# Two conditional bodies on TensorE change places

### What does this kernel compute?

```python
    def _L1_ffn_ref(x, gate_w, up_w, down_w, gate_scale, up_scale, down_scale):
        HIDDEN = 512
        INTER = 1376
        BATCH, SEQ = (2, 256)
        ...
        gate = jnp.einsum('bsh,ih->bsi', x, gate_w) * gate_scale
        up = jnp.einsum('bsh,ih->bsi', x, up_w) * up_scale
        inter = jax.nn.silu(gate) * up
        out = jnp.einsum('bsi,hi->bsh', inter, down_w) * down_scale
        return out
...
    x = _layernorm(x + _L1_ffn_ref(x, ...), axis=-1)
```

### What was edited?

The two conditional bodies stand in the other order. Their contents and their conditions are the same.

```diff
                 down(1, lambda t: None, w_lo)
 
+            with pe.If(lo_parts == 0):
+                feed_forward1(False)
             with pe.If(lo_parts != 0):
                 feed_forward1(True)
-            with pe.If(lo_parts == 0):
-                feed_forward1(False)
```

### Where does the old version spend its time?

The page is one execution under the profiler, slowest core; times in us unless marked ns, Lnnn a source line. Parts: engine busy times, 40 slices in busy tenths (PEclk is TensorE's granted clock), DMA queues, the critical chain, the costliest instruction groups (busy, mean ns, idle before and its releaser), DMA issues.

```text
span 573.3 us, 9060 instructions
## 1 busy us (share of the span) xinstructions
PE 549.3 (96%) x3575; PEld 437.1 (76%) x3576; DVE 312.9 (55%) x462; ACT 200.9 (35%) x342; POOL 328.4 (57%) x324
## 2 busy tenths in 40 slices
PE   9999989999999999999999997999996899999996
PEld 6766656788888888888888885888885678888884
DVE  5776746653554544330015678889996455544075
ACT  1477654232222222220000016668887243333000
POOL 2266401118996676576678684466565259977511
PEclk9999999999999999999999998999997999999998
DMA  8212100014446342112123124222230013322112
GB/s 281 106 55 57 38 1 2 1 35 170 145 152 196 112 127 70 43 45 67 38 77 91 54 93 100 67 57 57 65 86 20 1 37 95 106 74 66 47 55 91
DMA packets 24699, 44.12 MB, mean 77 GB/s; under 512 B 2513, under 2 KB 5842, under 8 KB 24658
## 3 DMA queue, kind: packets, MB, share of 16 engines
q1 hardware_dynamic: 20000, 34.44, 20.8%
q10 hardware_dynamic: 4658, 9.11, 4.8%
HBM read 37.25 MB, written 2.10 MB: 69 GB/s over the span
## 4 chain that ended last, share of the span: by engine, by line
PE 68%; issue 14%; POOL 12%; ACT 4%; DVE 2%; POOLq 0%; DVEq 0%; ACTq 0%
PE banks L498 20%; PE banks L500 19%; PE banks L502 14%; PE banks L609 3%; PE banks L567 2%; PE banks L589 2%; POOL z L375 2%; PE banks L516 2%; POOL ring L487 2%; POOL vs L382 2%; POOL cT L373 2%; POOL rstd L357 2%; POOL ring L483 1%; ACT vbd L1058 1%; PE banks L648 1%
## 5 line engine op out<-in xcount | busy, mean ns | idle before, releaser
L498 PE MATMUL banks<-xh,ring 128*128 128x512 f32 x400 | 159.1, 398 | 3.8 <-issue 3.4
L500 PE MATMUL banks<-xl,ring 128*128 128x512 f32 x400 | 157.2, 393 | 0.0
L487 POOL TENSOR_TENSOR ring<-raw,ring 128x512 fp32r<-128x512 f32 x75 | 100.2, 1336 | 5.9
L498 PEld LDWEIGHTS banks<-xh,ring 128*128 128x128 f32 x400 | 76.2, 190 | 20.5 <-issue 4.0
L500 PEld LDWEIGHTS banks<-xl,ring 128*128 128x128 f32 x400 | 76.1, 190 | 16.2 <-issue 0.5
L502 PE MATMUL banks<-xh,ring 128*128 128x512 f32 x224 | 87.2, 389 | 0.0
L483 POOL TENSOR_TENSOR ring<-raw,uscale 128x512 fp32r<-128x512 f32 x42 | 45.0, 1073 | 64.9 <-PE banks L502 51.7
L498 PE MATMUL banks<-ring,hid 128*128 128x512 f32 x184 | 71.8, 390 | 0.0
L502 PE MATMUL banks<-ring,hid 128*128 128x512 f32 x184 | 71.6, 389 | 0.0
L983 ACT CAST hid<-hf 128x512 fp32r<-128x512 f32 x46 | 28.5, 620 | 111.6 <-DVE hf L1240 74.8
L357 POOL TENSOR_TENSOR rstd<-mv,half 128x1 f32<-128x1 f32 x32 | 19.3, 603 | 80.4 <-DVE mv L1216 79.5
(11 more groups left out here) (138 smaller groups left out, 916.8 us busy)
## 6 DMA issues: line engine op xcount, KB each, us to landing
raw<-units SPq DMA_DIRECT2D x87, 256.0 KB, 2.7
scan<-units ACTq DMA_DIRECT2D x8, 1024.0 KB, 6.2
kbd<-kT SPq DMA_DIRECT2D x32, 128.0 KB, 2.4
x_tok<-x SPq DMA_DIRECT2D x1, 2048.0 KB, 10.7
out<-x_tok SPq DMA_DIRECT2D x8, 256.0 KB, 2.0
xT<-xT SPq DMA_DIRECT2D x4, 256.0 KB, 5.2
xT<-xT SPq DMA_DIRECT2D x2, 512.0 KB, 6.3
bias<-b SPq DMA_DIRECT2D x1, 768.0 KB, 4.0
```

The costliest lines, as they stand in the source:

```text
L487: nc.gpsimd.tensor_tensor(lo, w, hi.bitcast(F32), ALU.subtract).then_inc(w_ready, 1)
L498: nc.tensor.matmul(psum, sh, mh, start=first, stop=False)
L500: mm = nc.tensor.matmul(psum, sh, ml, start=False, stop=last and sl is None)
```

### What were the times without the change?

| what | before |
|---|---|
| median of 3 runs | 574.43 us (572.91 to 574.53) |
| the profiled execution: own time / span | 575.31 us / 573.3 us |
| busy: TensorE matmuls / VectorE / ScalarE / GpSimd | 549.3 / 312.9 / 200.9 / 328.4 us |
| TensorE's waits for `x_tok`, the only ones after 437.97 us | 3.9 us in 2, longest 2.3 us |

### Did it help?

Change in run time: -0.82%.

The changed kernel takes 569.24 us (median of 13 runs, 568.84 to 570.3); in the same comparison the kernel before took 574.43 us (13 runs, 570.4 to 576.71). The ratio is 0.9918, with a 95% interval of 0.9896 to 0.994. The profiled execution took 568.98 us, its span is 567.0 us, against 575.31 and 573.3 us before. In both the time stands 2.0 us above the span.

A forecast was written before the change was run, and what follows sets the result against it. TensorE was taken to set the time where the change acts: 2.9 us of gap plus 2.8 us of slow clock, less about 0.5 us, gives 5.2 us off 574.4 us: 569.2 us, range 567.8 to 573.0 us.

The forecast's parts named there:

- the idle time is the price of the jump: Between attention's last small products and the second feed-forward, TensorE's 3.41 us idle was read as the taken jump's price.
- the executed body behind the test would be entered at little cost: At the second feed-forward, TensorE should fall through into the executed body, with 0.5 us of the gap remaining.
- The rival: Entering a body after any test costs as much as the jump; time stays 574.4 us; within 0.3% had chance 0.13.
- the slow clock costs 2.8 us more and goes with the gap: Behind the gap the granted clock was 0.50 for 5.7 us; about 2.8 us lost there would be regained.
- 0.5 us should come off for vectors and tokens that are not ready: About 0.5 us taken off the gain for vectors and tokens that may be not quite ready.
- the moved jump would fit beside the last normalisation and store: A 3.4 us jump behind the body's last product fits in the 6 us of normalisation and stores.
- the gap's term: TensorE's idle gap ahead of the second feed-forward: 2.9 us go if 0.5 us of it remains.
- the deduction: About 0.5 us subtracted from the 5.7 us sum for vectors and tokens maybe not quite ready.

### Why was the prediction right?

The main cause: the kernel before took a jump over a body with 792 large matmuls ahead of the body that it executes. TensorE stood idle for 3.41 us, and the granted clock was 0.50 for about 6 us behind it. With the bodies in the other order the idle time is 0.07 us, the clock stays at 1.00 there, and the kernel goes from 574.43 to 569.24 us; 569.2 us was predicted, within 567.8 to 573.0 us.

- **That the idle time is the price of the jump: right, and only for a far one.** With the order of before and only 24 matmuls left in the body that is skipped, the gap was 0.47 us and the kernel took 569.33 us. With 264 left, the gap was 3.41 us, as with 792, and it took 574.36 us. That TensorE waits there for instructions to be fetched is argued, not shown. One packet of 16 KB on the instruction queue lies in the gap of both far jumps, and none in an idle stretch of 3.82 us without a jump, so a fetch goes with the far jump. But the packet starts 0.6 us after the last small product and takes 0.9 us, and what the rest of the 3.41 us is stays open. The Trainium skill, in Runtime: NRT & Kernel Launch, section Instruction fetch mechanics, says that a taken branch to a target outside the pages held waits for a fetch of the target's page; the gaps of 0.47, 3.41 and 3.41 us agree with it.
- **That the executed body behind the test would be entered at little cost: right.** The prediction left 0.5 us of the gap; 0.07 us remain, so this term was 3.4 us and not 2.9 us. The rival, that entering a body behind any test costs as much as the jump, falls with the same 0.07 us.
- **That the slow clock costs 2.8 us more and goes with the gap: right.** Counted from the start of the attention's last scores in both traces, the gain is 3.42 us at the first large product and 6.19 us behind 32 of them, 2.77 us more. The changed kernel with 3.8 us of idle time and no jump took 573.6 us and again showed 0.50 of the clock. The changed kernel with a delay of 2.75 us filled with matmuls kept the clock at 1.00 and took 571.83 us. So about half of the gain is the clock's.
- **That 0.5 us should come off for vectors and tokens that are not ready: right in kind, 0.8 us in size.** The chain from the last context product to the last token tile takes 11.04 us instead of 10.26 us, because VectorE has to finish a hidden product first and waits 2.69 us for ScalarE, which had not moved as far as TensorE.
- **That the moved jump would fit beside the last normalisation and store: right.** From the start of the last matmul to the end of the span are 6.0 us before and after, and without any branch the kernel took 568.85 us, with a ratio to before of 0.9914 where the change has 0.9918.

The terms as measured are 3.42 + 2.77 - 0.78 = 5.41 us, against 2.9 + 2.8 - 0.5 = 5.2 us as predicted: the gap's term was 0.5 us too small and the deduction 0.3 us too small, and the two errors partly cancelled.

That the forecast met the median to a tenth is luck. The prediction read the slow clock off one execution, with a mean granted clock of 0.988, and took it for all. Of 31 executions of the kernel before, the 7 whose mean granted clock was 0.993 or more took 570.8 to 571.7 us, about 2 us above the changed kernel, and the 5 at 0.984 or less took 576.1 to 578.5 us. The execution that was read happened to lie near the median.

### What carries over to other kernels?

Put the body that is usually executed directly behind the test, and let the rare one be skipped where the engine has nothing more to do: here a far taken jump cost 3.41 us on the path, and nothing that could be measured at the end. Read an idle gap of TensorE together with the granted clock behind it, since the slow clock cost 2.77 us here beside the gap's 3.42 us. What is gained at one point can be taken by the next engine in the chain, so count the gain at several marks from a common start, not from the span alone.

### What did the runs show of the hardware that was not expected?

The jump's price has a step: 0.47 us for 24 skipped matmuls, 3.41 us for 264 and the same for 792. Where between 24 and 264 the step lies was not tried, nor whether it depends on where the target stands in the program.

Later waits for token tiles can bring the slow clock too, and not in every execution. In the run with the filled delay TensorE waited 2.36 and 1.54 us for them and PEclk was 1.00 throughout; in the changed kernel it waited 2.76 us once and PEclk was 0.71 from 448 to 452 us. With a third of the body to skip, the clock was below 1.00 a second time behind a wait of about 2.4 us:

```profile
452.00:454.00 2.00, 0.82 (x4) 0.35 (x2) 1.09 (x5) 0.00 (x0) 2.00 (x2) 1.00 0.00 0
454.00:456.00 2.00, 0.82 (x6) 0.78 (x7) 0.33 (x1) 1.45 (x3) 0.20 (x2) 1.00 0.00 0
456.00:460.00 4.00, 3.29 (x12) 2.23 (x11) 2.90 (x8) 2.37 (x4) 0.74 (x2) 0.57 0.00 0
```

The idle time also makes the time uncertain. 31 runs of the kernel before spread over 7.7 us (570.75 to 578.46), in step with their mean granted clock. 10 runs of the changed kernel with idle time and no jump spread over 5.8 us, the 13 runs of the changed kernel itself over 1.5 us. The Trainium skill, in TensorE: Matmul & The Clock Gate, Part 1, says that activity releases the throttle, which is the default state, and gives the two levels as 1.2 and 2.4 GHz. The trace agrees: the granted clock is 0.50 behind the 3.41 us without matmuls and 1.00 again after about 6 us of products; the values between are stretches that hold both levels.
